# Two store targets by one unchecked load, edge fields in one table, keys chunk by chunk, in a graph network kernel

### What is the reference?

```
h  = layer_norm(feat) * ln1_g + ln1_b
fh, ft, fe = heads of h @ W_head.T, h @ W_tail.T, h @ W_ent.T     # 8 heads of 16
e  = leaky_relu(fh[src] * ft[dst], 0.2) . attn * log(deg)[dst] / 16
a  = softmax of e over the edges of each dst
f  = fe;  five times:  f = 0.85 * segment_sum(f[src] * a, dst) + 0.15 * fe
rst = f + feat;  x = ff2(relu(ff1(layer_norm(rst)))) + rst
# three graph convolutions, with dinv from the weighted in-degrees, self loops and
# norm = dinv[src] * edge_weight * dinv[dst]
h = relu(conv0(x)); h = relu(conv1(h)); out = conv2(h)
```

### What was edited?

- **Store targets.** SyncE loads both targets of a step into two registers with one instruction, ahead of its wait for `acc_ready`, without a check of their bounds.
- **One table.** The three fields of a tile lie beside each other, 3 x 512 bytes, in one table. The first copies write it field by field, 782 rows of 512 bytes each; an indirect gather then takes all three fields: 7 instead of 21 for items, 11 instead of 33 for windows. The buffers hold the fields interleaved, so the engines read them through views with a stride. The three window columns are stored in `cols_d` by three DMAs instead of one.
- **Keys.** The keys are stored by eight DMAs in an order in which each chunk's keys are contiguous in DRAM; SyncE's later loads take one contiguous piece for each partition, and a chunk's main part and its last part follow each other.

The rest of the diff follows the new views and counts in the other engines' programs. Its core:

```diff
-        srt = {n: dram("sorted_" + n, (TILES, P), d)
-               for n, d in (("src", I32), ("dst", I32), ("edge_weight", F32))}
+        FIELDS = ("src", "dst", "edge_weight")
+        srt = dram("sorted", (TILES, len(FIELDS), P), I32)
+        plain = [dram("sorted_" + n, (TILES, P), I32) for n in FIELDS]
...
-        item_key_d = dram("item_key_d", (KB * P, P))
+        item_key_d = dram("item_key_d", (CHUNKS, KB * P // CHUNKS, P))
...
-            for n in srt:
-                sp.dma_start(srt[n].rearrange("(a t) e -> a (t e)", a=2),
-                             a[n][0:TILES * P].rearrange("(a n) -> a n", a=2)).then_inc(edges_copied, 16)
+            for k, n in enumerate(FIELDS):
+                of = a[n] if n != "edge_weight" else a[n].bitcast(I32)
+                sp.dma_start(srt[:, k, :], of[0:TILES * P].rearrange("(t e) -> t e", e=P)).then_inc(edges_copied, 16)
...
-            sp.dma_start(item_key_d.rearrange("(k p) e -> p k e", p=P), row_f[1]).then_inc(key_out, 16)
+            steps = P // CHUNKS
+            for n in range(steps):
+                sp.dma_start(item_key_d.rearrange("c (k n) e -> n c k e", n=steps)[n],
+                             row_f[1][n * CHUNKS:(n + 1) * CHUNKS]).then_inc(key_out, 16)
...
-                    sp.dma_start(cols_d, U[:, 0:3 * WIN_ITEMS]).then_inc(win_out, 16)
+                    for n in range(3):
+                        sp.dma_start(cols_d[:, n * WIN_ITEMS:(n + 1) * WIN_ITEMS].rearrange("p (k e) -> p k e", e=P),
+                                     win_to[n]).then_inc(win_out, 16)
...
-                    chunks = item_key_d.rearrange("(r c) e -> c r e", c=CHUNKS)
                     for c in range(CHUNKS):
-                        sp.dma_start(key[c * HEADS:(c + 1) * HEADS, :].rearrange("p (r e) -> p r e", e=P),
-                                     chunks[c, 0:CI - 1].partition_broadcast(HEADS)).then_inc(key_in, 16)
-                    for c in range(CHUNKS):
+                        own = item_key_d[c].rearrange("r e -> (r e)")
+                        sp.dma_start(key[c * HEADS:(c + 1) * HEADS, :],
+                                     own[0:KEY_MAIN].partition_broadcast(HEADS)).then_inc(key_in, 16)
                         sp.dma_start(key_last[c * HEADS:(c + 1) * HEADS, :],
-                                     chunks[c, CI - 1].partition_broadcast(HEADS)).then_inc(key_in, 16)
+                                     own[KEY_MAIN:L].partition_broadcast(HEADS)).then_inc(key_in, 16)
...
+                            _, to = nc.values_load_multi_w_load_instructions(
+                                target[0:1, bass.ds(win_item(n, r, k), BG)], engines=(sp.engine,), min_val=0,
+                                max_val=WINDOWS + WIN_SPARE - 1, skip_runtime_bounds_check_because=WHY_WINDOWS)
                             sp.wait_ge(acc_ready, r * SLOTS + (steps_before(n) + k + 2))
                             for j in range(BG):
-                                to = sp.value_load(target[0:1, bass.ds(win_item(n, r, k, j), 1)], min_val=0,
-                                                   max_val=WINDOWS + WIN_SPARE - 1)
-                                sp.dma_start(adj[:, bass.ds(to, 1), :].rearrange("p w c -> p (w c)"),
+                                sp.dma_start(adj[:, bass.ds(to[j], 1), :].rearrange("p w c -> p (w c)"),
                                              win_acc[:, k, j, :]).then_inc(acc_out[k], 16)
...
+            tiles = srt.rearrange("t n e -> t (n e)")
             for k in range(KB):
-                for name, to in zip(("src", "dst", "edge_weight"), row_i):
-                    pool.indirect_dma_start(to[:, k, :], None, srt[name],
-                                            bass.IndirectOffsetOnAxis(ap=item_t[:, k:k + 1], axis=0)).then_inc(rows_in, 16)
+                pool.indirect_dma_start(row_all[:, k, :], None, tiles,
+                                        bass.IndirectOffsetOnAxis(ap=item_t[:, k:k + 1], axis=0)).then_inc(rows_in, 16)
...
             for k in range(KW):
-                for name, to in zip(("src", "dst", "edge_weight"), (win_rows[0], win_rows[2], win_rows[3])):
-                    to = to[:, k * P:(k + 1) * P]
-                    pool.indirect_dma_start(to if name == "edge_weight" else to.bitcast(I32), None, srt[name],
-                                            bass.IndirectOffsetOnAxis(ap=win_t[:, k:k + 1], axis=0)
-                                            ).then_inc(win_rows_in, 16)
+                pool.indirect_dma_start(win_all[:, k, :].bitcast(I32), None, tiles,
+                                        bass.IndirectOffsetOnAxis(ap=win_t[:, k:k + 1], axis=0)).then_inc(win_rows_in, 16)
```

More of the change, by code:

```diff
@@ L240, in gnn_stack @@
         dst_allw = hT[:, 2 * TILES:3 * TILES]
-        row_raw = [U[:, k * KB * P:(k + 1) * KB * P].rearrange("p (k e) -> p k e", e=P) for k in range(3)]
-        row_i = [row_raw[0].bitcast(I32), row_raw[1].bitcast(I32), row_raw[2]]
+        row_all = U[:, 0:3 * KB * P].bitcast(I32).rearrange("p (k n) -> p k n", k=KB)
+        row_i = [row_all[:, :, n * P:(n + 1) * P] for n in range(2)]
+        row_w = U[:, 0:3 * KB * P].rearrange("p (k n) -> p k n", k=KB)[:, :, 2 * P:3 * P]
         row_f = [ga_flat[:, TILES + k * KB * P:TILES + (k + 1) * KB * P].rearrange("p (k e) -> p k e", e=P) for k in range(3)]
@@ L266, in gnn_stack @@
         s_lower = sort_part(P)
-        win_rows = [U[:, k * WIN_ITEMS:(k + 1) * WIN_ITEMS] for k in range(3)] + [raw[:]]
+        win_all = U[:, 0:3 * WIN_ITEMS].rearrange("p (k n) -> p k n", k=KW)
+        win_src, win_dst, win_wt = (win_all[:, :, n * P:(n + 1) * P] for n in range(3))
+        win_bkt = U[:, 3 * WIN_ITEMS:4 * WIN_ITEMS].rearrange("p (k e) -> p k e", e=P)
+        win_rows = [win_src, win_bkt, win_dst, win_wt]
+        win_to = [win_src, win_bkt, win_dst, raw[:].rearrange("p (k e) -> p k e", e=P)]
         win_tmp = [U[:, 3 * WIN_ITEMS + k * WINDOWS:3 * WIN_ITEMS + (k + 1) * WINDOWS] for k in range(3)]
-        assert 3 * WIN_ITEMS + 3 * WINDOWS <= 2 * NB * F and 3 * F + 2 * D_FF <= WIN_ITEMS
+        assert 4 * WIN_ITEMS <= 2 * NB * F and 3 * WIN_ITEMS + 3 * WINDOWS <= 2 * NB * F and 3 * F + 2 * D_FF <= WIN_ITEMS
         cols_at = 2 * NB * F
@@ L459, in gnn_stack @@
         WHY_BOUNDED = "a count of the NB bounds at or below the item"
+        WHY_WINDOWS = "a window or a spare row after them"
         def buckets_of(pe, i):
@@ L483, in _ @@
         def _(sp):
-            in_rows = {n: a[n][0:TILES * P].rearrange("(p t) -> p t", p=P) for n in srt}
+            in_rows = {n: a[n][0:TILES * P].rearrange("(p t) -> p t", p=P) for n in FIELDS}
             sp.dma_start(dst_all, in_rows["dst"]).then_inc(dst_in, 16)
             sp.dma_start(dst_next, a["dst"][1:TILES * P + 1].rearrange("(p t) -> p t", p=P)).then_inc(dst_in, 16)
-            for n in srt:
-                sp.dma_start(srt[n].rearrange("(a t) e -> a (t e)", a=2),
-                             a[n][0:TILES * P].rearrange("(a n) -> a n", a=2)).then_inc(edges_copied, 16)
+            for k, n in enumerate(FIELDS):
+                of = a[n] if n != "edge_weight" else a[n].bitcast(I32)
+                sp.dma_start(srt[:, k, :], of[0:TILES * P].rearrange("(t e) -> t e", e=P)).then_inc(edges_copied, 16)
             sp.dma_start(h0[0:BN], nodes_of(a["x"])).then_inc(x_in, 16)
@@ L515, in _ @@
                 sp.wait_ge(sort_split, 1)
-                for n, v in (("src", s_raw.bitcast(I32)), ("dst", s_digit.bitcast(I32)), ("edge_weight", dst_allw)):
-                    sp.dma_start(srt[n].rearrange("t e -> (t e)").rearrange("(p t) -> p t", p=P),
-                                 v).then_inc(edges_copied, 16)
+                for k, v in enumerate((s_raw, s_digit, dst_allw)):
+                    sp.dma_start(plain[k].rearrange("t e -> (t e)").rearrange("(p t) -> p t", p=P),
+                                 v.bitcast(I32)).then_inc(edges_copied, 16)
                 sp.wait_ge(edges_copied, 16 * 6)
+                for k in range(len(FIELDS)):
+                    sp.dma_start(srt[:, k, :], plain[k]).then_inc(edges_copied, 16)
+                sp.wait_ge(edges_copied, 16 * 9)
             sp.sem_inc(edges_sorted, 1)
@@ L542, in _ @@
                     sp.wait_ge(win_cols, 4)
[L543 removed]
+                    for n in range(3):
+                        sp.dma_start(cols_d[:, n * WIN_ITEMS:(n + 1) * WIN_ITEMS].rearrange("p (k e) -> p k e", e=P),
+                                     win_to[n]).then_inc(win_out, 16)
                 if r0 == KEY_LOAD_AT:
[L546 to L548 removed]
+                    sp.wait_ge(key_out, 16 * steps)
+                    sp.wait_ge(win_out, 64)
                     for c in range(CHUNKS):
[L550 to L552 removed]
+                        own = item_key_d[c].rearrange("r e -> (r e)")
+                        sp.dma_start(key[c * HEADS:(c + 1) * HEADS, :],
+                                     own[0:KEY_MAIN].partition_broadcast(HEADS)).then_inc(key_in, 16)
```

(16 more changed lines are left out.)

2 lines of the change are left out of this document (1 added, 1 removed).

### What does the profiler show before the change?

One profiled execution on the slowest core, in us unless ns is written; L12 is line 12 of the kernel. 1 busy time (PEld: TensorE's weight loads), 2 busy tenths in 40 slices (PEclk: granted clock), 3 DMA queues, 4 the chain that ended last, 5 costly groups with the idle time before them and its releaser, 6 DMA issues.

```text
span 7682.0 us, 96654 instructions
## 1 busy us (share of the span) xinstructions
PE 4338.9 (56%) x19868; PEld 3743.1 (49%) x19869; DVE 3895.8 (51%) x8771; ACT 417.4 (5%) x1409; POOL 4129.5 (54%) x4109
## 2 busy tenths in 40 slices
PE   4544534516677777755555544555554555554799
PEld 1433434415566666744444433444443444443699
DVE  7554545677745555435555534555543555553411
ACT  0111101110000000000000000000000000000100
POOL 2566657611066666656666666666665666666000
PEclk9555555558955555555555555555555555555899
DMA  2333454405522222222222212222222222222376
GB/s 64 108 115 111 124 127 125 124 23 154 159 62 63 63 63 63 58 54 64 63 64 64 65 50 65 64 65 64 64 61 55 63 65 64 64 64 51 149 270 238
DMA packets 540070, 671.65 MB, mean 87 GB/s; under 512 B 102862, under 2 KB 425131, under 8 KB 529996
## 3 DMA queue, kind: packets, MB, share of 16 engines
q0 software_dynamic: 143584, 320.73, 15.8%
q1 hardware_dynamic: 393026, 345.94, 14.6%
q10 hardware_dynamic: 3418, 4.48, 0.2%
HBM read 511.17 MB, written 160.80 MB: 87 GB/s over the span
## 4 chain that ended last, share of the span: by engine, by line
another core or an unknown queue 28%; DVE 24%; PE 19%; issue 18%; DVEq 4%; DMA 3%; POOL 2%; SPq 1%; ACT 1%; ACTq 0%; POOLq 0%; PEldq 0%; PEld 0%
PE ps L1101 6%; DVE gap L1180 5%; DVE U L1205 4%; PE ps L876 4%; DVE U L1145 3%; PE ps L888 3%; DVE gap L1164 2%; PE ps L989 2%; DMA U<-edge_fe 2%; POOL U L680 2%; DVEq L1164 1%; DVE gap L1168 1%; DVEq L1180 1%; DVE gap L1160 1%
## 5 line engine op out<-in xcount | busy, mean ns | idle before, releaser
L680 POOL DMA_INDIRECT U<-tab_f,stage x3224 | 3197.0, 992 | 2100.9 <-issue 950.5
L888 PE MATMUL ps<-U 128*125 128x128 f32 x8160 | 2130.8, 418 | 458.7 <-DVE U L1205 233.3
L888 PEld LDWEIGHTS ps<-U 128*125 128x125 f32 x8160 | 1731.2, 300 | 667.7 <-issue 667.2
L876 PE MATMUL ps<-gap 128*128 128x125 f32 x2816 | 842.8, 453 | 1742.1 <-DVE gap L1168 1010.8
L876 PEld LDWEIGHTS ps<-gap 128*128 128x128 f32 x2816 | 657.5, 324 | 1927.7 <-DVE gap L1168 1097.6
L1180 DVE SCALAR_TENSOR_TENSOR gap<-gap,U,ps 128x125 f32<-128x125 f32 x1408 | 487.8, 346 | 1856.3 <-remote 1572.1
L680 POOL DMA_INDIRECT U<-tab_he,stage x806 | 839.5, 1042 | 597.9 <-ACT stage L746 283.0
L1145 DVE TENSOR_TENSOR U<-dloc,iota_p 128x500 f32<-128x500 f32 x1225 | 835.1, 682 | 577.7 <-DMA U<-tab_f,stage 517.6
L989 PE MATMUL ps<-U 125*128 x1632 | 421.6, 440 | 669.2 <-ACT U L783 409.9
L989 PEld LDWEIGHTS ps<-U 125*128 125x128 f32 x1632 | 362.6, 327 | 728.8 <-issue 728.8
L1205 DVE TENSOR_TENSOR U<-U,ex_it 128x512 f32<-128x512 f32 x1020 | 705.9, 692 | 0.0
(11 more groups left out here) (241 smaller groups left out, 2463.4 us busy)
## 6 DMA issues: line engine op xcount, KB each, us to landing
adj<-gap SPq DMA_DIRECT2D x1408, 64.0 KB
edge_fe<-U SPq DMA_DIRECT2D x204, 256.0 KB
U<-edge_fe SPq DMA_DIRECT2D x204, 256.0 KB, 3.0
U<-tab_f,stage POOLq DMA_INDIRECT x3224
ex_it<-adj SPq DMA_DIRECT2D x30, 1600.0 KB, 6.2
U<-adj SPq DMA_DIRECT2D x30, 1600.0 KB, 6.2
fe_a<-adj SPq DMA_DIRECT2D x15, 1600.0 KB, 6.2
U<-tab_he,stage POOLq DMA_INDIRECT x806
```

Source lines behind the costliest of these rows:

```text
L680: pool.indirect_dma_start(to[:, k, j, :], None, table, bass.IndirectOffsetOnAxis(ap=stage[:, k, j:j + 1], axis=0)).then_inc(got[k], 16)
L876: mm = nc.tensor.matmul(ps[:, 7 * BANK + j * CELL:7 * BANK + (j + 1) * CELL], hot_p[:, k % 2, j, :], prod[:, k % 2, j, :], start=True, sto ...
L888: mm = nc.tensor.matmul(ps[0:BN, bass.ds(b * F, F)], hot[:, k, j, :], ga[:, k, j, :], start=False, stop=False, skip_group_check=True)
```

### What were the times without the change?

| | |
|---|---|
| time, median of 3 runs | 7711.03 us (7701.76 to 7712.64) |
| the profiled execution's own time | 7684.18 us |
| its span | 7682.0 us |
| busy: PE, PEld (weight load) | 4338.9 us (56%), 3743.1 us (49%) |
| busy: DVE, ACT, POOL | 3895.8 us (51%), 417.4 us (5%), 4129.5 us (54%) |
| DMA | 671.65 MB, mean 87 GB/s |
| L680 POOL gathers, x3224 | 3197.0 us busy, 992 ns each |
| L581 SyncE stores to `adj` | 1408, 64.0 KB each |

### What was expected?

Waits, with no engine busy over 56%, were taken to bound the kernel. Terms -141 + 16 - 28 - 12 + 2 = -163 took 7684 to 7521 us, 7548 on the medians' footing; range 7350 to 7745.

### What happened to the run time?

Change in run time: -0.66%.

| | before | changed |
|---|---|---|
| time, median | 7707.73 us (4 runs, 7701.76 to 7712.64) | 7655.20 us (4 runs, 7642.17 to 7665.26) |
| ratio, 95% interval | | 0.9934 [0.9922, 0.9946] |
| profiled execution, its span | 7684.18 us, 7682.0 us | 7659.38 us, 7657.2 us |

What follows compares the result with a forecast made beforehand.

Steps and rivals of the forecast that it cites:

- The reading: Whole kernel: waits set the end; in the build POOL's gather bursts make TensorE's signals late, SyncE's instructions seemingly earlier.
- C: Rival, build stretches: SyncE's loop paces the build after all; step falls to 5.14 us, total 6999 us; chance 0.12.
- the build's term: Build stretches: one load of two targets saves 0.20 us a step, -141 us.
- The onset estimate: Build stretches: late signals move by 2.6 us, half the bursts grow from 12 to 16 gathers; 92 us saved.
- The linear estimate: Build stretches: six fewer of 15.5 SyncE instructions save 0.38 us a step, 267 us, as an upper end.
- The start: Kernel start: table copies on two engines delay the queue 25 to 26 us, fewer gathers give some back; +16 us.
- Rival D: Kernel start: copies at 6.7 GB/s an engine on two engines cost +74 us, builds unmoved; 7759 us, chance 0.13.
- The windows: Window gathers, from 553.5 us on: 22 fewer at 1.28 us each, -28 us.
- The keys: Key loads, from 1086.36 us: SyncE issues sooner, shortening POOL's 43.3 us stand; -12 us, bounds 0 and -40.
- It is no quicker: Key loads: contiguous 25.6 KB pieces load no quicker if what the load writes sets its pace; no size of its own.
- cols_d: Its three stores of 512-byte pieces, between SyncE's instructions at 1035.84 and 1049.56: +2 us, 0 to +10.
- B: Rival, build stretches: the build does not move, SyncE is a victim like the others; 7689 us, chance 0.30.

Runs made afterwards that it cites:

- the loop alone: The kernel before with only the change's store loop (one unchecked load of both targets, ahead of the wait): 0.9955 of its time, build 4290 us.
- leaving out the pair: The changed kernel without TensorE's pair of products in the build steps, VectorE adding its own factors instead: build 4222 us, 5.97 us a step in passes 2 to 4.

### Why the prediction missed

*The reading held.* Waits set the end; SyncE does not pace the build (C is refuted: without any store the step is 6.0 us); its instructions bring the late signals on earlier, and fewer of them move the onset from 7.0 to 9.2 us and bursts from 12 to 16 gathers. Half of the bursts got there (79 of 16 gathers, 51 of 12, of 155). By what path an instruction of SyncE delays a signal of TensorE no run shows.

*The step that failed* is the build's term, -141, measured -36 (-29 in the second profile, -44 with the loop alone). Both of its ends were wrong:
- The onset estimate took "a burst of 12 and its gap take 18.1 us for three steps; one of 16 would take 23.1 for four", the same gap behind both (the cycle of the earlier trace rows itself lasts 18.5, since some of its gathers take over 0.95 us). The gap grows, 3.08 to 3.76 us. That could have been read before: the 4.80 us in the earlier trace rows stand behind a burst of 23 gathers of the tail. The onset's other end, 13.7 us without SyncE, came from that tail too; with the build and without stores it is 10.8.
- The linear estimate rested on "the 28 groups ... take 144 / 28 = 5.14 us each". They do not: the row that was quoted counts 99 gathers in that stretch and not 112, because 7 of the 28 groups have three gathers and the window begins six gathers into the tail. Four gathers take 144 x 4 / 99 = 5.82 us in the tail. The room between a build step and a tail step was 0.30 us, not 0.98. Linearly that gives 6 x 0.30 / 15.5 = 0.12 us a step, 82 us, and C's price falls from 690 us to 211. Leaving out the stores took 0.11 us off the step of before, leaving out the pair, with the change's stores, 0.16: neither got down to the tail's 5.82.

*The start*, forecast +16, is +13.1. The copies on two engines at 43 GB/s and the queue 25 us later were as worked out. The Trainium skill's rule ("DMA: Bandwidth & Descriptors", "Why a DMA increments its semaphore by 16 and not by 1") gave two engines for 782 rows; the trace has 2.3, and 768 rows as 16 x 48 filled 93.1% of the sixteen. Rival D needed 14 GB/s an engine; they ran at 21.5.

*The windows*, forecast -28, are -27.6.

*The keys*, forecast -12, are 0: from turn 33 of the score loop (counted from 0, where the keys are loaded) to its last gather it takes 475 us before and 478 and 482 us in the changed kernel's two profiles. SyncE was free sooner, by far more than 12 us, but the stores behind the loads still waited in the DMA queue. "It is no quicker" held and should have had the term, though not for the reason given, "what the load writes": two transfers write the same keys at about twice the pace.

*cols_d* cost nothing visible: SyncE issued its three stores in 3.65 us at 1036.85, and the next edge_fe store only at 1053.15.

With the measured terms, -36 + 13 - 28 + 0 + 0 = -51 us, against -52 in the medians. That it fits so closely is luck: the terms come from two profiled executions that differ by 25 us in all, and the 26 us between lie mostly in the score stage. B, the build unmoved at 7689, was nearer than the forecast; the truth lies between the two.

What sets the gap behind a burst stays open: TensorE's signals come in a heap behind it. ScalarE's first staging there begins on average 2.1 us after POOL's last gather behind bursts of 12 (the kernel before), 2.8 behind 16 (the changed one), 3.1 behind 20 and 3.7 behind 24 (without the pair). The last packets of the gathers end 1.2 to 1.3 us after it in each case, so the heap comes later the longer the burst was, and the gathers' data do not. No run here names the path that the signals wait on.

### What carries over to other kernels?

Count what a stretch holds before dividing it: a bound from "the same loop without this work" is worth only as much as its number of steps. Where one engine runs in bursts and stands between them, fewer stops do not mean less standing; so plot the gap against the burst length first; here the long bursts of the tail already showed it. A transfer's outermost size is a design choice: 782 rows went over about two engines, 16 x 48 over all, and sixteen loads of eight partitions were slower than one of sixteen chunks, with pieces of 512 bytes and of 25.6 KB alike.

### What was not expected of the hardware?

- Making each piece of the key loads 25.6 KB instead of 512 bytes did not raise their pace: q1 moved 1.38 MB from 1097 to 1120 us, 60 GB/s, against 66 before. Two transfers with sixteen chunks on the outside did (141 GB/s with the stores among them).
- A stretch of the scores whose program did not change took 928 us in one kernel and 951 us in another (17 us more up to the same gather). Differences under 20 us there, read from one profile each, say nothing.
